# Six of fifteen gather matrices built on another engine, and three pieces of VectorE work put at other steps

### Which function is being tuned?

```python
x = x + _L1_ffn_ref(_layernorm(x, axis=-1), ...)     # x is 1024 tokens x 128

def _L1_ffn_ref(x, router_w, w1, w2):
    logits = xf @ router_w.T                           # N x 8
    top_vals, top_idx = jax.lax.top_k(logits, 2)
    gate = jax.nn.softmax(top_vals)
    comb = jnp.zeros((N, E)).at[jnp.arange(N)[:, None], top_idx].add(gate)
    for e in range(E):
        h = jax.nn.gelu(xf @ w1[e].T, approximate=False)
        out = out + comb[:, e:e + 1] * (h @ w2[e].T)
```

### Which lines change?

Pool makes the zero-one matrices of slot tiles 0 to 5, as soon as the places are known, and only then starts the eight transfers of homes; they count on a semaphore of their own. VectorE makes the matrices of tiles 6 to 14 at the steps at which it made them before. `place_gates` moves from step 19 to step 27, among the slot tiles. Experts 0 to 4 are added at steps 6, 10, 14, 18 and 21 and no longer at 4, 8, 12, 16 and 20.

```diff
+EARLY = 6
+ADDED = {6: 0, 10: 1, 14: 2, 18: 3, 21: 4, DENSE: 5}
@@ Pool
+            pool.wait_ge(s["where_ready"], 1)
+            for i in range(EARLY):
+                for t in range(TG):
+                    last = pool.tensor_scalar(picked[:, i, t, :], slot_no[:], where[:, t, i:i + 1], 1.0, ALU.is_equal, ALU.mult)
+                last.then_inc(s["picked_first"], 1)
             pool.wait_ge(s["in_fill"], 16)
             pool.wait_ge(s["place_ready"], 1)
             for t in range(TG):
@@ VectorE
             for n in range(STEPS):
                 low1_step(n)
-                if n % FC == 0 and 0 < n <= DENSE:
-                    add_expert(n // FC - 1)
+                if n in ADDED:
+                    add_expert(ADDED[n])
@@
                 if n == 16:
                     locate()
-                    pick(0)
                 if n == 17:
                     name_owners()
-                if n == 18:
-                    pick(1)
-                if n == 19:
+                if n == DENSE + 3:
                     place_gates()
-                if PICK <= n < PICK + SLOTS - 2:
+                if PICK + EARLY - 2 <= n < PICK + SLOTS - 2:
                     pick(n - PICK + 2)
@@ TensorE
                 pe.wait_ge(s["rows_ready"], 1)
-                pe.wait_ge(s["picked_ready"], i + 1)
+                if i < EARLY:
+                    pe.wait_ge(s["picked_first"], i + 1)
+                else:
+                    pe.wait_ge(s["picked_ready"], i - EARLY + 1)
```

More of the change, by code:

```diff
@@ L256, in build_program @@
             consts_ready spare_ready in_fill in_homes rows_hi rows_ready mask_ready rank_ready place_ready owner_ready where_ready sent
-            picked_ready xsTp xsT_ready y_ready y_sent y_last in_first in_last summed""".split()
+            picked_first picked_ready xsTp xsT_ready y_ready y_sent y_last in_first in_last summed""".split()
         s = {n: sem(n) for n in names}
```

### Where does the old version spend its time?

One profiled execution on the slowest core, in us unless ns is written; L12 is line 12 of the kernel. 1 busy time (PEld: TensorE's weight loads), 2 busy tenths in 40 slices (PEclk: granted clock), 3 DMA queues, 4 the chain that ended last, 5 costly groups with the idle time before them and its releaser, 6 DMA issues.

```text
span 263.0 us, 6124 instructions
## 1 busy us (share of the span) xinstructions
PE 220.0 (84%) x2100; PEld 151.8 (58%) x2100; DVE 198.4 (75%) x569; ACT 144.5 (55%) x255; POOL 136.8 (52%) x176
## 2 busy tenths in 40 slices
PE   8979998796999996857957789989856699999972
PEld 2535795443555554544746666667634687887652
DVE  6673649678888887689798987997995458776674
ACT  1132357768444443366877686758541355667670
POOL 7729861405987867384343655915857002444500
PEclk9999999869999997995686889999999599999999
DMA  6900543010111105122000000220000100001132
GB/s 228 386 6 11 142 91 111 0 31 4 30 36 57 30 0 115 64 80 82 0 2 1 4 2 1 82 80 4 0 5 6 20 2 24 26 26 34 42 90 80
DMA packets 12746, 13.38 MB, mean 51 GB/s; under 512 B 5440, under 2 KB 9792, under 8 KB 12592
## 3 DMA queue, kind: packets, MB, share of 16 engines
q1 hardware_dynamic: 10880, 11.12, 14.6%
q0 software_dynamic: 736, 1.05, 1.4%
q10 hardware_dynamic: 1104, 0.87, 1.0%
HBM read 10.29 MB, written 1.70 MB: 46 GB/s over the span
## 4 chain that ended last, share of the span: by engine, by line
PE 53%; DVE 24%; issue 8%; ACT 8%; DMA 4%; POOL 1%; SPq 1%; DVEq 0%; ACTq 0%; POOLq 0%
DMA attention_or_experts<-ctx_v 4%; PE ps L1635 3%; DVE attention_or_experts L1209 3%; PE ps L1667 3%; PE ps L1449 3%; PE ps L1451 3%; PE ps L1450 3%; PE ps L1653 2%; ACT kM L630 2%; DVE attention_or_experts L999 2%; DVE keys_or_scores L1008 2%; PE ps L1602 2%; PE ps L1510 2%; PE ps L1579 2%; PE ps L1466 2%
## 5 line engine op out<-in xcount | busy, mean ns | idle before, releaser
L1209 DVE SCALAR_TENSOR_TENSOR attention_or_experts<-ps,attention_or_experts 128x512 f16<-128x512 f32 x47 | 32.1, 687 | 16.9 <-ACT attention_or_experts L746 16.7
L741 ACT ACTIVATE ps<-ps 128x512 f32<-128x512 f32 x47 | 27.7, 590 | 16.7 <-PE ps L1579 16.5
L558 POOL DMA_INDIRECT slots_y<-kM,slot_home x15 | 14.4, 957 | 31.6 <-DVE kM L1225 30.6
L1602 PE MATMUL ps<-keys_or_scores,attention_or_experts 128*128 128x128 f16 x128 | 23.9, 223 | 8.2 <-DVE attention_or_experts L1209 6.2
L746 ACT ACTIVATE attention_or_experts<-ps 128x512 f16<-128x512 f32 x47 | 27.8, 594 | 0.0
L538 POOL TENSOR_TENSOR attention_or_experts<-attention_or_experts 128x1024 f16<-128x1024 f32 x8 | 17.3, 2164 | 19.4 <-ACT attention_or_experts L705 19.4
L1302 PE MATMUL ps<-idle 128*128 128x512 f16 x82 | 23.0, 435 | 3.7 <-ACT kT L589 1.6
L1603 PE MATMUL ps<-keys_or_scores,attention_or_experts 128*128 128x128 f16 x128 | 23.9, 223 | 1.5 <-issue 1.5
L1604 PE MATMUL ps<-keys_or_scores,attention_or_experts 128*128 128x128 f16 x128 | 23.9, 223 | 0.0
L1602 PEld LDWEIGHTS ps<-keys_or_scores,attention_or_experts 128*128 128x128 f16 x128 | 12.8, 100 | 15.0 <-issue 11.5
L652 ACT ACTIVATE attention_or_experts<-ps 128x512 f32<-128x512 f32 x18 | 10.7, 597 | 19.2 <-PE ps L1451 19.2
(11 more groups left out here) (256 smaller groups left out, 730.5 us busy)
## 6 DMA issues: line engine op xcount, KB each, us to landing
raw<-w_second SPq DMA_DIRECT2D x5, 512.0 KB, 3.5
raw<-w_first SPq DMA_DIRECT2D x9, 192.0 KB, 2.4
raw<-w_second SPq DMA_DIRECT2D x6, 256.0 KB, 2.8
attention_or_experts<-ctx_v SPq DMA_DIRECT2D x1, 1056.0 KB, 9.6
rw<-rows ACTq DMA_DIRECT2D x1, 512.0 KB, 6.8
ctxT<-ctx_t SPq DMA_DIRECT2D x1, 512.0 KB, 7.1
kS<-xhi SPq DMA_DIRECT2D x8, 64.0 KB, 2.1
kS<-xlo SPq DMA_DIRECT2D x8, 64.0 KB, 2.0
```

What stands on the lines that cost most here:

```text
L741: a.activation(up_bank(n), up_bank(n), ACT.Gelu, scale=1 / (XS * XS)).then_inc(s["gelu"], 1)
L1209: v.scalar_tensor_tensor(elo[:, n % 4, :], up_bank(n), HS, ehi[:, n % 4, :], ALU.mult, ALU.subtract)\
L1602: mm(o, ehi[:, n % 4, ts], we[:, e, FC + c, 0, :], start=(c == 0 and t == 0), stop=False, skip_group_check=True)
```

### How fast was the old version?

| | |
|---|---|
| time, median of 3 runs (lowest to highest) | 264.32 us (264.26 to 265.21) |
| profiled execution: time, span | 264.95 us, 263.0 us |
| busy over the span: TensorE, VectorE, ScalarE, Pool | 84%, 75%, 55%, 52% |
| mean granted TensorE clock | 0.928 |
| TensorE, 190 to 200 us: busy | 6.72 us |
| VectorE, one zero-one matrix of a slot tile: four operations of 128x128 (60 in all, mean) | 254 ns each |
| VectorE, one expert added: four operations (32 in all, mean) | 343 ns each |
| Pool, one pass over 128x512, 32-bit (16 in all, mean) | 624 ns |
| Pool, one indirect transfer of homes (8 in all, mean) | 992 ns |

### What was predicted before the run?

VectorE was to set the pace up to the first slot tile, then TensorE. 264.3 - 1.6 gave about 262.7 us, about 256 if the stall disappeared; predicted 262.0 us for a partly shrinking stall, range 255.5 to 265.0 us.

### Faster or slower?

Slower: a run takes 0.98% more time than it did.

| | before | after |
|---|---|---|
| time, median of 38 runs each | 264.92 us | 267.37 us |
| ratio after to before, 95% interval | | 1.0098 (1.0074 to 1.0122), slower |
| profiled execution: time, span | 264.95 us, 263.0 us | 266.5 us, 264.6 us |
| VectorE, TensorE, Pool: busy share of the span | 75%, 84%, 52% | 73%, 82%, 58% |
| mean granted TensorE clock | 0.928 | 0.948 |

The kernel became slower by 1.0%.

What follows compares the result with a forecast made beforehand.

Steps and rivals of the forecast that it cites:

- the price of this hold-up: Stall from 201 to 205 us: VectorE idles 3.96 us; if moved with the transfers, no time gained or lost.
- Pool's 24 operations would take 4 to 7 us: New matrix operations on Pool, estimated at a quarter to a half of 624 ns for 512 columns.
- The transfers would end near 210 us: Transfers of homes on Pool end near 210 us instead of 203.5, before the first results need them.
- The idle 4 us at 201 to 205 us: VectorE idles 3.96 us with finished operands; stall falls on last transfers of homes, might move with them or disappear.
- the likelier of two cases: The stall moves with the transfers and comes back among the slot tiles; sum 264.3 - 1.6, about 262.7 us.
- The rival that was named as the strongest: Stall lands where TensorE limits, lowers clock for longer, costs 4 us more: 266.7 us; slower by over 0.5% had 0.14.
- a clock that stays low for longer: Part of the slower case: the stall, landing where TensorE is the limit, lowers its clock for longer.
- 1.6 us of TensorE's wait ahead of step 17 would go: Between low halves of steps 16 and 17, tile 0's matrix and an addition leave; 1.6 of 1.76 us wait goes.
- The gates were an item for which nothing was counted: Gates, 1.52 us on VectorE from 198.81 to 200.33, leave the stretch; TensorE works without a gap then, so nothing counted.
- The matrices would be ready early enough: Pool's first matrix for the slot tiles is early enough despite 4 to 7 us for the 24 operations.
- their absence from VectorE among the slot tiles: Matrices for tiles 2 to 5 leave VectorE in the slot stage, where TensorE is the limit; counted as nothing.

### Why was the prediction wrong?

The forecast was 262.0 us (255.5 to 265.0), faster; the kernel went from 264.92 to 267.37 us, slower by 1.0% (0.74% to 1.22%). The main cause is the series of eight indirect transfers by which Pool writes the homes: made later by the matrices that Pool now builds first, it falls among the slot tiles, and holds TensorE's gathers up for longer. With these transfers left out, the kernels before and after both took 0.982 of the time before (0.9729 to 0.9904 and 0.9727 to 0.9914). From step 13 to step 46 the series cost 4.88 us before (72.94 against 68.06 us) and 8.04 us after (75.71 against 67.67 us), with all that follows from it; 3.16 us more, less 0.39 us that the change gains without the series, is the 2.77 us by which the stretch grew. And with the series alone put 17 us later, by idle work on Pool in the kernel before, the time rose by 1.6% (0.7% to 2.4%). The step that failed is the price of this hold-up: the forecast let it move with the transfers at its old cost or less, and it cost 3.16 us more.

- **Pool's 24 operations would take 4 to 7 us.** This term was mis-sized. They took 16.73 us, 716 ns each. The estimate scaled a multiplication of 512 columns (624 ns) down to 128. The trace before had nearer rows, in Pool's groups by shape:

```profile
L457 POOL TENSOR_SCALAR wsp<-raw 128x128 f16<-128x128 f32 x9 | 2.7, 297 | 2.9 <-PE ps L1468 2.8
...
L499 POOL TENSOR_SCALAR tri<-rt 128x128 f16<-128x128 f32 x1 | 0.7, 657 | 0.0
```

  The second is a comparison like the new ones, of the same size: 657 ns against 297 ns for a multiplication. 24 of it make 15.8 us. The Trainium skill, "GPSIMD Engine Reference", section "Engine selection", calls one-input elementwise work on this engine "roughly line-rate", next to VectorE; here the same comparison of 128 columns took Pool 716 ns and VectorE 254 ns, and the measurement decides. The size of this term does not decide the outcome alone: with cheaper operations, 10.80 us in all, the series still fell among the slot tiles and held a gather up.
- **The transfers would end near 210 us, before the first results need the homes.** The last of them started at 219.72 us, and the homes were back at 224.98 us, with several results waiting. So five transfers of results went out 1.27 us apart, a second series, and during it came one more hold-up (ScalarE waited 3.62 us up to 229.96 us). With the cheaper operations on Pool the results did not queue up, and there was none.
- **The idle 4 us at 201 to 205 us belong to the train of transfers and move with it.** This was the likelier of two cases, and it is what happened. But its price was taken to stay the same or shrink, and this decided the outcome. It rose by 3.16 us, which is more than the whole expected gain. The rival that was named as the strongest, a hold-up that lands where TensorE is the limit and costs 4 us more, with 266.7 us, is close to what came out; a chance of 0.14 for slower was too little, since the sum for the likelier case had no term for it. Its other half, a clock that stays low for longer, did not come: the mean granted clock was 0.73 and 0.93 from 200 to 210 and from 210 to 220 us before, and 1.00 and 0.83 from 210 to 220 and from 220 to 230 us after. The time went into waiting: ScalarE waited 11.6 us for gathers that were held, and 6.1 us before.
- **1.6 us of TensorE's wait ahead of step 17 would go.** VectorE did gain, 2.1 us from step 13 to 20 (15.76 to 13.68 us). (The addition that stood in that gap was the fourth expert's, not the third's.) But it then ran ahead of TensorE and ScalarE and waited at step 21. Without the transfers 1.17 us of it were left at step 24 (26.17 against 25.00 us), and 0.70 us went back by step 31 (16.24 against 16.94 us). The gates now stand there; with the matrices back on VectorE and only the additions and gates moved, these steps took 16.91 us. The gates were an item for which nothing was counted. What the relief of VectorE is worth without the series is 0.39 us of the stretch. The stretch holds one addition more in the kernel after, and steps 3 to 13 one less: with the additions at their old steps these took some 15.55 us in three traces and 16.76 us in one, with the additions moved 15.01 us in two and 16.22 us in two. So some 0.54 us more may have been gained ahead of the stretch, by an estimate from these eight traces; 2.77 - 0.54 = 2.23 us is near the 2.45 us by which the median time rose.
- **The matrices would be ready early enough, and their absence from VectorE among the slot tiles worth nothing.** With the slow Pool matrices kept and the transfers left out, the stretch was no longer than in the kernel before without its transfers (67.67 against 68.06 us), so late matrices do not explain the loss.

What stays open is where in the chip the gathers are held. In five kernels the gather that was held longest was copied 1.57 to 1.73 us behind the end of the last transfer instruction of homes: 205.12 against 203.47 us before, 222.28 against 220.68 us after, 203.20 against 201.47 us with the matrices back on VectorE, 223.88 against 222.24 us with the cheaper operations on Pool, 225.21 against 223.64 us with the series put late. The operands and the gather itself were done 2.9 to 6.6 us before the copy. The end of the series is not the only release: in two of the five a gather before that one was held too, and copied while the series still ran (at 215.63 us after, at 217.91 us with the series put late). Nor is the copy all that was late. In the kernel before TensorE itself stood still inside the gather and inside the dense product behind it, without a wait that the profile shows:

```profile
201.97 0.22 PE L1635 MATMUL ps<-kS,kM 128*128 128x128 f16 x1 [1.00 <-issue]
203.39 0.23 PE L1603 MATMUL ps<-keys_or_scores,attention_or_experts 128*128 128x128 f16 x1 [1.15 <-issue]
```

Whether TensorE's signal, its write or its issue is late was not tried. Why gathers suffer that much, while the dense steps during the first six transfers of the kernel before did not (steps 13 to 20 took 15.76 us with and without the transfers), is open too.

### What carries over to other kernels?

Before work is moved to an engine, look for a row with the same operation and shape on that engine, in the small groups as well; a scaled row of another operation was wrong by a factor of 2.4 at the least here. And before a stretch of transfers is pushed behind other work, ask what it holds up at its new place and whether it makes a second queue behind it; a hold-up that "only moves" has to be priced again where it lands. An idle stretch that no dependency explains is worth one run with the suspect left out: here it was 1.8% of the time, more than anything the change moved about.

### What did the hardware show that was not expected?

A series of Pool's indirect transfers 1.27 us apart held up the hand-over from TensorE to ScalarE by up to 6.6 us (a gather ended at 217.24 us and was copied from 223.88 us on, with the cheaper operations on Pool), though the eight transfers of homes move 8 KB each. The same eight transfers 2.2 us apart did not: steps 20 to 24 took 10.58 us in place of 15.45 us. The Trainium skill, "SBUF — State Buffer", section "Who interferes with whom", has it that "PE and ACT never wait on anyone" at the memory's ports. TensorE and ScalarE did lose time to Pool's transfers here; whether at those ports or elsewhere no run shows.

On 128 columns, a comparison with a number from each partition took Pool 716 ns and a multiplication by such a number 376 ns; a comparison with a constant took 657 ns and a multiplication by a constant 297 ns.
